# Last experts of group 1: up products from unscaled rows, bias times deviation as one-row products, one relu per unit; first stage and order tables new

**Profiler page.** One profiled execution on the slowest core, in us unless ns is written; L12 is line 12 of the kernel. 1 busy time (PEld: TensorE's weight loads), 2 busy tenths in 40 slices (PEclk: granted clock), 3 DMA queues, 4 the chain that ended last, 5 costly groups with the idle time before them and its releaser, 6 DMA issues.

```text
span 267.4 us, 5593 instructions; the slowest of 8 cores (263.0 to 267.4 us)
## 1 busy us (share of the span) xinstructions
PE 243.1 (91%) x2000; PEld 197.0 (74%) x2000; DVE 194.2 (73%) x685; ACT 111.8 (42%) x259; POOL 105.9 (40%) x163
## 2 busy tenths in 40 slices
PE   7699999799989999999999999999989997876693
PEld 7337767689966998779987889878966784555583
DVE  4867599467889668996776978647577588756973
ACT  2377653432142613344323542244524641762272
POOL 2675303565153972047422546440026424222410
PEclk9999999869999999999999999999999999999888
DMA  7995002996009400086004000000000000000001
GB/s 157 235 369 164 4 0 61 245 319 230 1 5 215 101 2 1 29 297 257 2 1 161 0 2 0 4 0 2 2 0 1 0 4 0 0 2 1 1 12 29
DMA packets 6091, 19.51 MB, mean 73 GB/s; under 512 B 1600, under 2 KB 2544, under 8 KB 5680
## 3 DMA queue, kind: packets, MB, share of 16 engines
q1 hardware_dynamic: 6064, 19.16, 24.4%
HBM read 18.81 MB, written 0.34 MB: 72 GB/s over the span
## 4 chain that ended last, share of the span: by engine, by line
PE 72%; DVE 12%; issue 5%; DMA 4%; POOL 3%; ACT 2%; SPq 0%; POOLq 0%; DVEq 0%
PE ps L1663 14%; PE ps L1689 13%; PE ps L1664 12%; PE ps L891 3%; PE ps L882 3%; PE ps L731 3%; PE ps L2076 2%; PE ps L874 2%; DMA work<-c_scratch 2%; PE ps L2091 2%; PE ps L1104 1%; PE ps L1145 1%; PE ps L1064 1%; DMA ctx<-in_ctx 1%; PE ps L1075 1%
## 5 line engine op out<-in xcount | busy, mean ns | idle before, releaser
L1772 POOL TENSOR_TENSOR work<-work 128x256 f32<-128x256 f32 x64 | 45.4, 727 | 47.7 <-DMA work<-c_scratch 25.9
L1736 ACT ACTIVATE work<-ps 128x256 f32<-128x256 f32 x88 | 33.4, 383 | 65.6 <-PE ps L1664 65.2
L1689 PE MATMUL ps<-raw,work 128*128 128x128 f32 x352 | 48.4, 277 | 1.8 <-POOL work L1772 1.8
L1785 DVE SCALAR_TENSOR_TENSOR work<-work,ps 128x256 f32<-128x256 f32 x88 | 36.4, 414 | 18.3 <-ACT work L1736 17.3
L1689 PEld LDWEIGHTS ps<-raw,work 128*128 128x128 f32 x352 | 44.8, 192 | 5.0 <-POOL work L1772 2.2
L1663 PE MATMUL ps<-yT_expert,raw 128*128 128x256 f32 x144 | 45.6, 399 | 0.8 <-ACT vd L1305 0.6
L1664 PE MATMUL ps<-yT_expert,raw 128*128 128x256 f32 x144 | 43.6, 385 | 0.0
L1792 DVE SCALAR_TENSOR_TENSOR work<-work,ps 128x256 f32<-128x256 f32 x88 | 36.5, 415 | 1.7
L1664 PEld LDWEIGHTS ps<-yT_expert,raw 128*128 128x128 f32 x144 | 27.9, 194 | 4.0
L1663 PEld LDWEIGHTS ps<-yT_expert,raw 128*128 128x128 f32 x144 | 23.8, 194 | 5.3 <-DVE work L1792 1.8
L663 POOL TENSOR_TENSOR raw<-raw,minus_half 128x2 f32<-128x2 f32 (+3 forms) x13 | 10.8, 836 | 32.1 <-DVE raw L695 18.3
(11 more groups left out here) (252 smaller groups left out, 445.6 us busy)
## 6 DMA issues: line engine op xcount, KB each, us to landing
work<-c_scratch SPq DMA_DIRECT2D x16, 256.0 KB, 7.3
raw<-in_experts SPq DMA_DIRECT2D x3, 1152.0 KB, 14.4
raw<-in_experts SPq DMA_DIRECT2D x4, 768.0 KB, 10.5
work<-c_scratch SPq DMA_DIRECT2D x4, 512.0 KB, 5.5
raw<-in_experts SPq DMA_DIRECT2D x2, 960.0 KB, 13.3
w_x<-in_w_x SPq DMA_DIRECT2D x1, 896.0 KB, 17.2
w_c<-in_w_c SPq DMA_DIRECT2D x1, 576.0 KB, 9.5
raw<-in_experts_up SPq DMA_DIRECT2D x1, 512.0 KB, 10.9
```

Source lines behind the costliest of these rows:

```text
L1689: last = nc.tensor.matmul(d_bank[:, i * P:(i + 1) * P], prod[:, i * P:(i + 1) * P], weight(K, p, j, 2), start=False, stop=j == J - 1 and i ...
L1736: act.activation(V.th[n % 3], K.bank[up_bank(p, g, j)][:, 0:GC], ACT.Tanh, scale=0.5).then_inc(K.th_ready.sem, 1)
L1772: pool.tensor_tensor(prod, prod, V.c[:, r, :], ALU.mult).then_inc(K.hid_made.sem, 1)
L1785: dve.scalar_tensor_tensor(out=V.gate[n % 2], in0=V.th[n % 3], scalar=1.0, in1=bank[:, 0:GC], op0=ALU.add, op1=ALU.mult).then_inc(K.gate_m ...
```

**Timings so far.**

| what | value |
|---|---|
| time, median of 3 | 269.66 us (268.17 to 269.70) |
| profiled execution | 269.14 us; span of its slowest core (core 3) 267.4 us |
| spans of the 8 cores | 263.0 to 267.4 us |
| busy in the span | PE 91%, PEld 74%, VectorE 73%, ScalarE 42%, GpSimd 40% |
| chain that ended last | PE 72%, DVE 12%, issue 5%, DMA 4%, POOL 3%, ACT 2% |
| TensorE busy, 0 to 14.1 us | 9.63 of 14.1 us |
| TensorE busy, 14.1 to 28 us | 13.80 of 13.9 us |
| TensorE busy, 240 to 247 us | 4.88 of 7 us, granted clock 1.00 |
| TensorE busy, 247 to 252 us | 2.77 of 5 us, granted clock 1.00 |
| TensorE busy, 252 to 256 us | 3.83 of 4 us, granted clock 0.57 |
| TensorE busy, 256 to 260 us | 3.65 of 4 us, granted clock 1.00 |
| TensorE busy, 264 to 267.5 us | 0 |

**Computes.**

```python
def _L3_ffn_ref(h, router_w, rn_g, rn_b, w1, ln_g, ln_b, w2, on_g, on_b):
    def layer_norm(x, gamma, beta):
        mu = jnp.mean(x, axis=-1, keepdims=True)
        var = jnp.mean(jnp.square(x - mu), axis=-1, keepdims=True)
        return (x - mu) * jax.lax.rsqrt(var + EPS_LN) * gamma + beta
    h_norm = layer_norm(h, rn_g, rn_b)
    g = jax.nn.softmax(jnp.einsum('bsd,ed->bse', h_norm, router_w), axis=-1)
    top2_w, top2_idx = jax.lax.top_k(g, 2)
    top2_w = top2_w / (jnp.sum(top2_w, axis=-1, keepdims=True) + EPS_GATE)
    hid = jnp.einsum('bsd,edh->bseh', h, w1)
    hid = jax.nn.relu(layer_norm(hid, ln_g, ln_b))
    expert_out = jnp.einsum('bseh,ehd->bsed', hid, w2)
    ...
    out = jnp.sum(top2_out * top2_w[..., None], axis=-2)
    return layer_norm(out, on_g, on_b)
x = x + jnp.tanh(g_xattn[0]) * _L0_xattn_ref(_layernorm(x, axis=-1), ctx_768, ...)
x = x + jnp.tanh(g_ffn[0]) * _L0_ffn_ref(_layernorm(x, axis=-1), ...)
...
x = x + jnp.tanh(g_ffn[3]) * _L3_ffn_ref(_layernorm(x, axis=-1), ...)
```

**Change tried.**

- F3.1, up products: `w1g` (w1 with the gain of the layer norm in its columns) takes the unscaled turned rows. For positive r, relu(r z g + b) is r relu(z g + b s) with s = 1/r, the deviation. So b s is added in PSUM by products of one row (a row of biases with the turned row of deviations), the relu needs neither scale nor bias and takes both halves of a unit in one instruction, and r goes into the routing weight. GpSimd makes the deviation by a power of one half. The scaling, turning and copying of rows for each unit leave F3.1; group 0 keeps them.
- `w1g` and the turned biases are prepared in advance: GpSimd spreads the gains on a diagonal, TensorE multiplies it with ones (two products of 512 columns) and turns the biases, VectorE multiplies w1 with the result.
- In F3's routing the softmax's division is folded into the last one.
- Start: the zeros and ones of `vd_small` are both written by VectorE, the diagonal is made by GpSimd independently of them, and of the first keys' spread GpSimd does one half and VectorE the other. The rows' broadcast load is issued after three others.
- All four order strings are new; the diff shows only their ends.

```diff
+F3.0 downF2.1*4 F3.0 downF2.1 F3.0*3 A3.1*3 F3.0*5 A3.1 F3.0*2 A3.1*2 F3.0 A3.1*3 F3.0 A3.1*4 F3.0 A3.1 F3.0*2 F3.1*4
+upF3.1*2 F3.1 upF3.1*9 downF3.1*4 upF3.1 downF3.1*4
...
+A3.0*2 gateF2.1 A3.0 frontF2.1 gateF2.1*2 F3.0 A3.1*3 F3.0*2 A3.1 F3.0*3 A3.1 F3.0 A3.1*2 F3.0*2 A3.1*3 F3.0 A3.1 F3.0
+A3.1 F3.0 A3.1 F3.0*2 F3.1*3 unitsF3.1*10
...
+F3.1*2 routeF3.1 outF3.0 routeF3.1 outF3.0 mixF3.1*4 outF3.1 outF3.0 mixF3.1*2 outF3.1 mixF3.1*2 outF3.1*2
...
-    sp.dma_start(K.rows[:, :], A["rows"].to_broadcast([P, N_ROWS])).then_inc(K.rows_loaded, 16)
     load(K.cT[A1][0:DC, :], "ctxT", K.ctxT_loaded)
     load(K.w_c[0:DC, :], "w_c", K.w_c_loaded)
     load(K.router[:, :], "router", K.router_loaded)
+    sp.dma_start(K.rows[:, :], A["rows"].to_broadcast([P, N_ROWS])).then_inc(K.rows_loaded, 16)
     load_experts(F0)
     load(K.w_x[:, :], "w_x", K.w_x_loaded)
...
     else:
-        pool.wait_ge(K.fill, DIAG_FILLED)
-    for y in range(2):
-        last = pool.tensor_tensor(V.kbd[i][:, y, :, :], K.kT[p][:, t, y, :].unsqueeze(1).to_broadcast([P, HP, SEQ]),
-                                  K.diag[:, :].unsqueeze(2).to_broadcast([P, HP, SEQ]), ALU.mult)
+        pool.wait_ge(K.diag_steps, DIAG_FILLED)
+    for y in range(1 if (p, g) == (A0, 0) else 2):
+        last = keys_spread(pool, K, p, i, t, y)
     last.then_inc(K.kbd_ready.sem, 1)
...
+def keys_spread(engine, K, p, i, t, y):
+
+    return engine.tensor_tensor(K.v[p].kbd[i][:, y, :, :], K.kT[p][:, t, y, :].unsqueeze(1).to_broadcast([P, HP, SEQ]),
+                                K.diag[:, :].unsqueeze(2).to_broadcast([P, HP, SEQ]), ALU.mult)
+
+
+def first_keys_spread_vector(nc, dve, K):
+
+    for i in range(TG):
+        yield
+        if i == 0:
+            dve.wait_ge(K.k_ready, 1)
+            dve.wait_ge(K.diag_steps, DIAG_FILLED)
+        keys_spread(dve, K, A0, i, i, 1).then_inc(K.first_kbd, 1)
 
 
 S_SMALL = ((CA, CB), (CC, CD))
...
     def scores(i):
         pe.wait_ge(K.kbd_ready.sem, K.kbd_ready.value(p, g, i + 1))
+        if (p, g) == (A0, 0):
+            pe.wait_ge(K.first_kbd, i + 1)
         banks = S_SMALL[i]
...
         over_sum(R.cw, R.tmp, 0.0, 1.0)
+    elif p == F3:
+        V, cw = K.v[p], K.v[p].cw[g]
+        dve.wait_ge(K.exp_ready.sem, K.exp_ready.value(p, g, 1))
+        dve.tensor_reduce(R.sum, R.masked, axis=AX.X, op=ALU.add).then_inc(steps.sem, steps.one())
+        best8(nc, dve, R, steps, R.masked)
+        top_left(nc, dve, R, steps, R.padded["masked8"], 8, k, 0.0)
+        dve.tensor_tensor(R.biased, R.masked, R.left[:, :, 0:8], ALU.subtract).then_inc(steps.sem, steps.one())
+        dve.wait_ge(steps.sem, steps.value())
+        dve.tensor_reduce(R.inv, R.biased, axis=AX.X, op=ALU.add).then_inc(steps.sem, steps.one())
+        dve.wait_ge(steps.sem, steps.value())
+        dve.scalar_tensor_tensor(out=R.sum, in0=R.sum, scalar=1e-8, in1=R.inv, op0=ALU.mult, op1=ALU.add)\
+            .then_inc(steps.sem, steps.one())
+        dve.wait_ge(steps.sem, steps.value())
+        dve.reciprocal(R.inv, R.sum).then_inc(steps.sem, steps.one())
+        dve.wait_ge(steps.sem, steps.value())
+        dve.tensor_tensor(cw, R.biased, R.inv.to_broadcast([P, TG, E]), ALU.mult).then_inc(steps.sem, steps.one())
+        if g:
+            dve.wait_ge(K.std_made.sem, K.std_made.ended(p, g))
+            dve.reciprocal(V.rinv[:, g], K.std[:, :, 0:P:P // E3]).then_inc(steps.sem, steps.one())
+            dve.wait_ge(steps.sem, steps.value())
+            dve.tensor_tensor(cw[:, :, 0:E3], cw[:, :, 0:E3], V.rinv[:, g], ALU.mult).then_inc(steps.sem, steps.one())
     else:
         dve.wait_ge(K.exp_ready.sem, K.exp_ready.value(p, g, 1))
         over_sum(R.masked, R.e, 0.0, 1.0)
         best8(nc, dve, R, steps, R.masked)
...
+        yield
+        pe.wait_ge(K.forms_ready, 1)
+        pe.wait_ge(K.gains_spread, x + 1)
+        pe.wait_ge(K.pads_filled, 1)
+        if x:
+            pe.wait_ge(K.w1g_made, 1)
+        nc.tensor.matmul(bank, K.ones, K.gain_rows.rearrange("p q d -> p (q d)"), start=True, stop=True)\
+            .then_inc(K.gains_psum, 1)
+    yield
+    pe.wait_ge(K.w1g_made, 2)
+    pe.wait_ge(K.biases_placed, 1)
+    for c in range(2):
+        last = nc.tensor.transpose(bank[:, c * P:(c + 1) * P], K.bpad[:, c, :], K.ident[:, :])
+    last.then_inc(K.bT_psum, 1)
 
 
...
+def last_ups_tensor(nc, pe, K):
+    p, g = F3, 1
+    V, L, yT = K.v[p], K.ln[p], K.yT_f[turn(p, g) % 2]
+
+    def deviations_turned(i):
+        pe.wait_ge(K.std_made.sem, K.std_made.value(p, g, i + 1))
+        if i:
+            pe.wait_ge(K.route_steps.sem, K.route_steps.value(p, g, 1))
+        else:
+            pe.wait_ge(K.mix_steps.sem, K.mix_steps.ended(p, 0))
+        nc.tensor.transpose(K.bank[STD3[i]][:, P:2 * P], K.std[:, i, :], K.ident[:, :]).then_inc(K.stdT_psum.sem, 1)
+
+    def biases_added(i):
+        pe.wait_ge(K.bT_ready, 1)
+        pe.wait_ge(K.stdT_ready.sem, K.stdT_ready.value(p, g, i + 1))
+        if i:
+            pe.wait_ge(K.hid_ready.sem, K.hid_ready.value(p, g, E3))
+        for c in range(2):
+            at = c * GC + i * P
+            for e in range(E3):
+                row = slice(e * P // E3, e * P // E3 + 1)
+                last = nc.tensor.matmul(K.bank[Z3[e]][:, at:at + P], V.bT[row, c * P:(c + 1) * P],
+                                        V.stdT[row, i * P:(i + 1) * P], start=False, stop=True, skip_group_check=True)
+                if c:
+                    last.then_inc(K.gu_psum.sem, 1)
+
+    for i in range(TG):
+        for e in range(E3):
+            yield
+            pe.wait_ge(L.yT_ready.sem, L.yT_ready.value(p, g, i + 1))
+            if i == 0 and e == 0:
+                pe.wait_ge(K.w1g_made, 2)
+                pe.wait_ge(K.hid_ready.sem, K.hid_ready.ended(p, 0))
+            elif i == 0 and e == 2:
+                pe.wait_ge(K.ysT3_ready.sem, K.ysT3_ready.ended(p, 0))
+            elif i == 0 and e == 3:
+                pe.wait_ge(L.yT_ready.sem, L.yT_ready.value(p, g, 2))
+            for c in range(2):
+                at = c * GC + i * P
+                nc.tensor.matmul(K.bank[Z3[e]][:, at:at + P], K.w1g[:, e, c * P:(c + 1) * P], yT[:, i * P:(i + 1) * P],
+                                 start=i == 0 and c == 0, stop=False, skip_group_check=True)
+    for i in range(TG):
+        yield
+        deviations_turned(i)
+        yield
+        biases_added(i)
+
...
+def last_downs_tensor(nc, pe, K):
+    p, g = F3, 1
+    V = K.v[p]
+
+    def down(n):
+        pe.wait_ge(K.hid_ready.sem, K.hid_ready.value(p, g, n + 1))
+        used = n - len(DOWN3)
+        if used >= 0:
+            pe.wait_ge(K.mix_steps.sem, K.mix_steps.value(p, g, used + 1))
+        elif n == 1:
+            pe.wait_ge(K.var_steps.sem, K.var_steps.ended(p, g))
+        for c in range(2):
+            last = nc.tensor.matmul(K.bank[DOWN3[n % len(DOWN3)]][:, 0:D], V.hid[g][n % E3][:, c * P:(c + 1) * P],
+                                    K.w2[:, 2 * (n % E3) + c, :], start=c == 0, stop=c == 1)
+        last.then_inc(K.down_done.sem, 1)
+
+    for n in range(N3[g]):
+        yield
+        down(n)
...
+def last_units_scalar(nc, act, K):
+    p, g = F3, 1
+    V = K.v[p]
+    for i in range(TG):
+        yield
+        act.wait_ge(K.stdT_psum.sem, K.stdT_psum.value(p, g, i + 1))
+        act.activation(V.stdT[:, i * P:(i + 1) * P], K.bank[STD3[i]][:, P:2 * P], ACT.Copy).then_inc(K.stdT_ready.sem, 1)
+        for e in range(E3):
+            n = i * E3 + e
+            yield
+            act.wait_ge(K.gu_psum.sem, K.gu_psum.value(p, g, n + 1))
+            if n >= E3:
+                act.wait_ge(K.down_done.sem, K.down_done.value(p, g, n - E3 + 1))
+            act.activation(V.hid[g][e].rearrange("p (c q) -> p c q", c=2),
+                           K.bank[Z3[e]].rearrange("p (c t) -> p c t", c=2)[:, :, i * P:(i + 1) * P], ACT.Relu)\
+                .then_inc(K.hid_ready.sem, 1)
 
...
+    dve.tensor_copy(K.bpad[:, :, 0:P:P // E3].rearrange("p c e -> p e c"), K.ln3_b.rearrange("p (e c) -> p e c", e=E3))\
+        .then_inc(K.biases_placed, 1)
+    for x in range(2):
+        yield
+        dve.wait_ge(K.w3_steps, 3)
+        dve.wait_ge(K.gains_psum, x + 1)
+        part = slice(2 * x, 2 * x + 2)
+        dve.tensor_tensor(K.w1g[:, part, :], w1[:, part, :], K.bank[R_BANK].rearrange("p (e h) -> p e h", e=2), ALU.mult)\
+            .then_inc(K.w1g_made, 1)
+
+
+def l3_prepare_pool(nc, pool, K):
+
+    yield
+    pool.wait_ge(K.down_done.sem, K.down_done.ended(F1, 1))
+    pool.memset(K.plus_half[:, :], 0.5)
+    pool.memset(K.ones, 1.0)
+    pool.memset(K.std, 0.0)
+    pool.memset(K.bpad, 0.0).then_inc(K.pads_filled, 1)
+    for x in range(2):
+        yield
+        if x:
+            pool.wait_ge(K.gains_psum, 1)
+        pool.tensor_tensor(K.gain_rows, K.ident[:, :].unsqueeze(1).to_broadcast([P, 4, P]),
+                           K.ln3_g[:, 4 * x:4 * x + 4].unsqueeze(2).to_broadcast([P, 4, P]), ALU.mult)\
```

(165 more changed lines are left out.)

232 lines of the change are left out of this document (101 added, 131 removed).

**Estimate beforehand.** TensorE was taken to bound nearly the whole kernel, with gains at its two ends. Terms of -1.4 us (start), +0.8 (middle) and -1.7 (tail) summed to -2.3 us, giving 267.4 us, range 264.9 to 270.0.

**Outcome.** The kernel now needs 2.8% less time.

| | before | after |
|---|---|---|
| time, median | 269.68 us (268.17 to 270.06, 4 runs) | 262.14 us (260.81 to 264.98, 4 runs) |
| ratio | | 0.9724, 95% interval 0.9666 to 0.9782 |
| profiled execution | 269.14 us, span 267.4 us | 263.26 us, span 261.5 us |
| spans of the 8 cores | 263.0 to 267.4 us | 257.5 to 261.5 us |
| granted clock, mean of a core | 0.974 to 0.991 | 0.980 to 1.000 |

The kernel is 7.5 us faster. The medians are over all executions; the ratios and their intervals leave out the few in which one die ran longer at a lower clock, or which lay over 1.5% above the kernel's fastest. TensorE works as long as before (243.6 us against 243.1); what went is its idle time.

What follows compares the result with a forecast made beforehand.

Steps and rivals of the forecast that it cites:

- noise: Middle of the kernel: the new order tables shift work everywhere, taken as noise of about 1.5 us.
- The clock: Last stage: with no TensorE gap of 1.8 us ahead of the units, TensorE's clock should hold; no separate size.
- The tail: Last stage: ups run under variances and powers, last down ends near 261.4 us, last mix starts 1.7 us sooner.
- the price of the bias products: Last stage: eight one-row pairs, each assumed to cost as much as an up pair, 0.45 us.
- The start's term: Head of the kernel: spread keys come about 2 us sooner, TensorE idles less; 1.4 us saved.
- the middle: Between the ends: preparation adds 2.2 us of TensorE work, partly held by idle time at seams; 0.8 us lost.
- the strongest way to end slower: Clock falls in the tail (2 us), 2.2 us preparation lands in full stages, new order loses 1 us: 271.5 us.

**Why the prediction was wrong.**

The prediction said 267.4 us, 2.3 us less, with 264.9 us as its lower end; the kernel took 262.14 us beside 269.68.

**The main cause: new orders of pieces, above all one that took a chain of routing operations on VectorE out of the attention's path.** With two reorderings alone in the old kernel, the time fell to 0.9841 of what it was, 4.3 us of the measured 7.5. The larger one is at the seam between the attention of group 1 and the last experts of group 0 (218 to 243 us): with it alone the old kernel took 0.9881 of its time, 3.2 us less (1.1 to 5.3). With group 0's second routing part put forward in the changed kernel, the time was 0.9903, 4.8 us more than the change; that run overshoots, since it brings a wait of TensorE of 3.53 us and the half clock behind it on all eight cores. On a core with full clock the start of the last experts' first products moved from 243.39 to 240.81 us. The rest is mostly the new last stage, 2.3 to 2.5 us. By these figures the seam is the largest single part, but its interval doesn't exclude that the last stage is worth as much.

**The step that failed: the order strings were taken for noise.** The prediction said that the new tables shift work everywhere and put them down as plus or minus 1.5 us, with no term. It read the last stage closely and the stage before it not at all, though the numbers stood in the chain of waits of before, which on core 3 ran through twelve pieces of routing on VectorE (start us, us, what):

```profile
228.53 0.18 DVE route L1910
...
230.93 0.17 DVE raw L1917
231.10 0.35 DVE raw L2213
```

The change held both halves of the remedy: all four scalings now come before the second routing, and the routing has become a program of its own, which VectorE's order string can place (`routeF3.0` stands in a part of that string that the excerpt of the diff leaves out). A second such place was missed too: one down product of F0.0 waited 0.8 to 1.8 us at 48 us; moving it alone in the old kernel gave 0.9917, 2.2 us.

**The clock was looked for in the wrong place.** The prediction spoke of the clock in the last stage only. In the profile before, it fell on three of eight cores behind the wait at 48 us, and those cores ended 3.4 us or more above the four that never fell before the last stage; two of the three fell once more later. In the metric the slowest core counts: on average, over twelve executions before and five after, the change took 5.4 us off the shortest of the eight spans (262.9 to 257.5 us) and 7.7 off the longest (268.0 to 260.2). Moving the down product took 0.3 us off the shortest and 2.1 off the longest, so what it gains is clock. That the clock would hold in the last stage was right: it was 1.00 on every core up to the last product, where before every core had lost 1.7 us. But that was worth little: the old stage took 15.4 to 15.9 us with that loss and 15.25 on a core without it.

**The tail was right in kind and too small.** Predicted were 1.7 us; from the forms to the last product the new stage takes 12.93 us where the old one takes 15.45 (15.25 on a core of the old algebra that kept full clock), 2.3 to 2.5 us. The term that was wrong is the price of the bias products: eight of them were taken at the 1.8 us of eight full products and took 0.73 us. The reason is that their rows lie at 0, 32, 64 and 96: with all eight on row 0 they took 2.02 us. The Trainium skill, "TensorE: Matmul & The Clock Gate", section "Part 3: Packing small matmuls — row/col tiling", says that products in different 32-row strips of the array run side by side; the trace agrees, with 2.02 us against 0.73, a factor of 2.8. Of the 2.1 us saved on two tiles only about 0.9 us reach the end (13.8 us predicted for the stage, 12.93 measured), since the downs then wait for ScalarE's relus, four in 1.21 us.

**The start's term was wrong as well.** The prediction had the first spread keys 2 us sooner and 1.4 us gained. On core 0, at full clock, the first score products start at 14.26 us, where before it was 13.91, and TensorE is busy 23.07 us of the first 28, before 23.16: at most 0.2 us gained, since the context's products ahead of the scores began 0.5 us later. For the middle it had 0.8 us lost to the preparation, -0.6 us in all at 218 us; measured is -0.1 us on core 0. There TensorE's idle time up to 217.8 us fell by 1.5 us, 1.1 of them between 45 and 50 us, and the preparation's 2.1 us of TensorE work, sized as predicted, fell in a stretch of full work. How much of it was hidden, no run took apart. With the old chain of the start put back in the new order, the time was 0.9828, but by another wait (of 2.56 us, for a memset that had come late), so that run does not price the start. The prediction's sum for the strongest way to end slower gives 271.8 us from its own terms (269.7 - 1.4 + 2.2 - 1.7 + 2 + 1), not 271.5; nothing hung on it.

**What stays open.** The three parts (orders 4.3 us; last stage 2.3 to 2.5; start and preparation about nil) sum to a little less than the 7.5 us. The rest lies within the intervals and in where the clock falls, which differs from run to run. The new last stage was priced from traces; no run put it alone into the old kernel.

**What to carry to other kernels.**

When two streams share an in-order engine, look for work that nobody needs yet and that stands ahead of work that another engine waits for; splitting a program so that its late-needed part can be placed by itself was worth at least about as much here (3.2 us, with 1.1 to 5.3 in the interval) as the new algebra of the last stage (2.3 to 2.5 us). In a diff with new order tables, follow the chain of waits through every stage with idle TensorE time, and do not give the tables a nil. A short wait of TensorE can cost more than its length when the clock falls behind it (a core that waited 1.81 us at 48 us then lost 3.4 us of clock), and it is the slowest of eight cores that counts; and the one-row products were cheap here only because they lay in different strips.

**What the runs showed of the hardware.**

- Eight float32 products of one row with 128 columns: 0.73 us on rows 0, 32, 64 and 96, 2.02 us all on row 0. Eight products of 128 rows with 128 columns took 1.95 to 2.05 us. So one row by itself saved nothing; the strips did.
- The same idle time does not always bring the clock down: with 1.47 us idle between 45 and 50 us core 2 of the kernel before kept a clock of 1.00, and with 1.24 us core 1 went to a mean of 0.66 in the next 5 us. With waits of 3.3 to 3.5 us all eight cores went down. The Trainium skill, "TensorE: Matmul & The Clock Gate", section "What's actually happening", says that a gate passes half or all of the pulses of a 2.4 GHz clock, by how busy the array has been; the trace agrees in that a pair of 256-column products takes 1.92 us behind the wait and 1.03 us at full clock.
